# Cross-attention: the products with ones spread over two slots, the score tiles in other places, and another order in the prologue

## What was changed

The product with ones over one sum of three slots was one call of eight matmuls in one slot; now each of its halves (`e` = 0 and 1) has a slot of its own, in two neighbouring slots of three. In each slot the second score tile, which stood between the two halves of the scores, stands behind them, next to the third. The places of the inversions and of the output parts in the slots move accordingly. In the prologue VectorE normalises each unit right after its statistics, ScalarE's square roots follow in fixed places, and the score tiles are computed from the third unit on, one or two behind each matmul of the query projection, instead of four behind each group of four matmuls from the second unit on.

```diff
--- before.py
+++ after.py
@@ -27,17 +27,19 @@
 AHEAD = 8
 PROBS = 4
 SUMS = SLOTS // 3
-INVERT_AT = [(2, 3), (3, 1), (3, 3), (4, 1)]
+INVERT_AT = [(3, 3), (4, 0), (4, 2), (4, 3)]
 ROWS_SLOT = 10
 OUT_PARTS = 4
 OUT_COLS = HIDDEN // OUT_PARTS
-OUT_AT = [(0, 9), (1, 0), (1, 1), (1, 3)]
+OUT_AT = [(0, 10), (1, 1), (1, 3), (1, 4)]
 DIVIDE_AT = 1
 TOKENS = BATCH * QUERIES
 
 UNIT_TILES = [1, 3, 4, 4, 4]
 UNIT_AT = [sum(UNIT_TILES[:u]) for u in range(len(UNIT_TILES))]
 UNITS = len(UNIT_TILES)
+TILES_FROM_UNIT = 2
+STD_AFTER = [("q", 0, 3), ("x", 1, 3), ("q", 1, 0), ("q", 1, 1)]
 LN_TILES = sum(UNIT_TILES)
 FILL_BANKS = [0, 1, 2, 3, 5]
 CONSTS = 10
@@ -294,18 +296,19 @@
                                           skip_group_check=True, tile_position=(0, ROW * r))
             mm.then_inc(pv_done, 1)
 
-        def add_denominators(pe, b, j):
-
-            pe.wait_ge(summed, 2 * (SUMS * b + j) + 2)
-            if j == 0:
+        def add_denominators(pe, b, j, e):
+
+            if e == 0:
+                pe.wait_ge(summed, 2 * (SUMS * b + j) + 2)
+            if j == 0 and e == 0:
                 wait_over(pe, den_taken, BLOCKS * b)
-            for e in range(2):
-                for r in range(TILES_R):
-                    own_q = sums[0:LANES, j % 2, r, :].rearrange("p (g e q) -> p g e q", g=BLOCKS, e=2)[:, :, e, :]
-                    mm = nc.tensor.matmul(den[ROW * r:ROW * (r + 1), :, :], ones[0:LANES, e, :], own_q,
-                                          start=(j == 0 and e == 0), stop=(j == SUMS - 1 and e == 1),
-                                          skip_group_check=True, tile_position=(0, ROW * r))
-            mm.then_inc(den_done, 1)
+            for r in range(TILES_R):
+                own_q = sums[0:LANES, j % 2, r, :].rearrange("p (g e q) -> p g e q", g=BLOCKS, e=2)[:, :, e, :]
+                mm = nc.tensor.matmul(den[ROW * r:ROW * (r + 1), :, :], ones[0:LANES, e, :], own_q,
+                                      start=(j == 0 and e == 0), stop=(j == SUMS - 1 and e == 1),
+                                      skip_group_check=True, tile_position=(0, ROW * r))
+            if e == 1:
+                mm.then_inc(den_done, 1)
 
 
 
@@ -567,7 +570,6 @@
                                     ).then_inc(mask_added, 1)
             for u in range(1, UNITS):
                 statistics(u)
-            for u in range(1, UNITS):
                 normalise(u)
             dve.wait_ge(consts, CONSTS)
             for unit in FIRST_TILES[0:MAX_TILES]:
@@ -611,9 +613,8 @@
                                          scale=ln_weights[:, 0, c:c + 1]).then_inc(drained, 1)
                 else:
                     nc.scalar.copy(qT[:, c, PAIR_Q * UNIT_AT[u]:PAIR_Q * UNIT_AT[u] + w], src).then_inc(drained, 1)
-                    if (u, c) == (0, BLOCKS - 1):
-                        for later_unit in range(1, UNITS):
-                            std(later_unit)
+                if (kind, u, c) in STD_AFTER:
+                    std(STD_AFTER.index((kind, u, c)) + 1)
             act.wait_ge(consts, CONSTS)
             spread_rows(act, 0)
             act.wait_ge(mask_added, 2)
@@ -651,11 +652,11 @@
                 for h in range(BLOCKS):
                     mm = nc.tensor.matmul(bank, wqT[:, h, 128 * c:128 * (c + 1)], xT[u % 2][:, h, 0:w],
                                           start=(h == 0), stop=(h == BLOCKS - 1))
-                mm.then_inc(filled, 1)
-                if u > 0:
-                    for unit in FIRST_TILES[tile:tile + 4]:
+                    if h == BLOCKS - 1:
+                        mm.then_inc(filled, 1)
+                    for unit in FIRST_TILES[tile:tile + (h + 5) // 4] if u >= TILES_FROM_UNIT else ():
                         score_tile(pe, unit)
-                    tile += 4
+                        tile += 1
             pe.wait_ge(drained, FILLS)
             pe.wait_ge(consts, CONSTS)
             turn_rows(pe, ("rows", 0))
@@ -666,16 +667,14 @@
                     if tiles:
                         score_tile(pe, tiles[0])
                     begin_scores(pe, b, k)
-                    score_blocks(pe, b, k, (0, 1))
+                    score_blocks(pe, b, k, range(BLOCKS))
                     if tiles:
                         score_tile(pe, tiles[1])
-                    score_blocks(pe, b, k, (2, 3))
-                    if tiles:
                         score_tile(pe, tiles[2])
-                    if k >= 5 and k % 3 == 2:
-                        add_denominators(pe, b, k // 3 - 1)
-                    elif k == 2 and b > 0:
-                        add_denominators(pe, b - 1, SUMS - 1)
+                    if k >= 5 and k % 3 != 1:
+                        add_denominators(pe, b, (k - 5) // 3, (k - 5) % 3)
+                    elif k in (0, 2, 3) and b > 0:
+                        add_denominators(pe, b - 1, (k + SLOTS - 5) // 3, (k + SLOTS - 5) % 3)
                     if k > 0:
                         times_values(pe, b, k - 1)
                     elif b > 0:
@@ -689,7 +688,9 @@
                             project_out(pe, unit)
             pe.wait_ge(exped, BATCH * SLOTS)
             times_values(pe, end, SLOTS - 1)
-            add_denominators(pe, end, SUMS - 1)
+            add_denominators(pe, end, SUMS - 2, 1)
+            for e in range(2):
+                add_denominators(pe, end, SUMS - 1, e)
             for part in range(OUT_PARTS):
                 project_out(pe, ("out", BATCH // 2 - 1, part))
```

## What the kernel has to compute

```python
mu, var = mean(x), var(x)                       # over the hidden axis
xn = (x - mu) * rsqrt(var + 1e-5) * gamma + beta
Q = split_heads(xn @ Wq.T)                      # 32 x 32 x 56 x 16
K = V = split_heads(ctx)                        # 32 x 32 x 1500 x 16
scores = einsum('bhsd,bhtd->bhst', Q, K) * 16 ** -0.5
scores = where(mask, scores, -inf)
probs = softmax(scores)
attn = einsum('bhst,bhtd->bhsd', probs, V)      # joined to 32 x 56 x 512
return x + attn @ Wout.T
```

## Baseline

| | |
|---|---|
| time, median of 3 runs (lowest to highest) | 1595.49 us (1591.05 to 1601.37) |
| the profiled execution: its time, its span | 1601.01 us, 1599.3 us |
| TensorE (PE) busy, share of the span | 1432.5 us, 90% |
| VectorE (DVE) | 1074.8 us, 67% |
| GpSimd (POOL) | 1121.6 us, 70% |
| ScalarE (ACT) | 753.0 us, 47% |
| granted TensorE clock, mean over the span, share of full speed | 0.967 |
| score tiles, TensorE (L237), 1536 | 528.1 us busy |
| scores, TensorE (L276) | 517.6 us busy |
| product with values, TensorE (L291) | 382.1 us busy |
| product with ones, TensorE (L305) | 124.1 us busy |
| exponential, ScalarE (L359), 384 | 673.7 us busy, 1754 ns each |
| DMA | 224.94 MB, 141 GB/s over the span |

### Profiler output for the unedited kernel

The page is one execution under the profiler, slowest core; times in us unless marked ns, Lnnn a source line. Parts: engine busy times, 40 slices in busy tenths (PEclk is TensorE's granted clock), DMA queues, the critical chain, the costliest instruction groups (busy, mean ns, idle before and its releaser), DMA issues.

```text
span 1599.3 us, 66930 instructions
## 1 busy us (share of the span) xinstructions
PE 1432.5 (90%) x30464; PEld 1057.1 (66%) x30464; DVE 1074.8 (67%) x3356; ACT 753.0 (47%) x623; POOL 1121.6 (70%) x403
## 2 busy tenths in 40 slices
PE   4878989899999999999998999999998999999886
PEld 3335667667676666767676766767676676767675
DVE  6334767677777677777776767777777777777730
ACT  1123545455555445454554544555554544555553
POOL 1002768787877687877777777787777878777786
PEclk7887999999999899999999989999999999999999
DMA  9101444444444444443435444444444444444320
GB/s 292 54 0 64 154 159 152 148 151 149 147 143 150 151 163 140 154 156 142 160 127 174 153 138 146 152 147 141 151 165 165 152 146 161 150 154 145 132 90 7
DMA packets 39164, 224.94 MB, mean 141 GB/s; under 512 B 4546, under 2 KB 4578, under 8 KB 26882
## 3 DMA queue, kind: packets, MB, share of 16 engines
q1 hardware_dynamic: 38882, 220.68, 40.8%
HBM read 216.90 MB, written 3.77 MB: 138 GB/s over the span
## 4 chain that ended last, share of the span: by engine, by line
PE 71%; ACT 15%; DVE 8%; issue 5%; DMA 1%; SPq 0%; POOL 0%; ACTq 0%; POOLq 0%; DVEq 0%
PE ps L276 21%; PE ps L237 15%; ACT probs L359 14%; PE ps L291 14%; PE ps L305 7%; DVE masked L324 6%; PE ps L268 5%; PE ps L253 4%; PE ps L652 4%; DVE den_inv L348 1%; ACT sums L610 1%; DMA probs<-in_x 1%; DVE stats L540 0%; DVE tile_max L324 0%; ACTq L358 0%
## 5 line engine op out<-in xcount | busy, mean ns | idle before, releaser
L324 DVE CUSTOM_DVE_ANT_0 masked<-ps,mask_tile 112x500 bf16<-112x500 f32 x1536 | 978.3, 672 | 438.8 <-PE ps L237 422.9
L359 ACT ACTIVATE probs<-ps,mask_bias 125x1792 f32<-125x1792 f32 x384 | 673.7, 1754 | 712.3 <-PE ps L276 712.2
L405 POOL TENSOR_TENSOR sums<-probs 125x1792 f32<-125x1792 f32 x128 | 512.1, 4001 | 439.2 <-ACT probs L359 439.2
L237 PE MATMUL ps<-kT,qdb 32*112 32x500 bf16 x1536 | 528.1, 415 | 45.6 <-DVE tile_max L324 31.6
L276 PE MATMUL ps<-qd,kT 32*125 32x112 f32 x12288 | 517.6, 278 | 10.3 <-issue 10.3
L409 POOL TENSOR_TENSOR sums<-sums,probs 125x1792 f32<-125x1792 f32 x128 | 510.3, 3986 | 14.6 <-ACT probs L359 5.3
L276 PEld LDWEIGHTS ps<-qd,kT 32*125 32x125 f32 x12288 | 497.1, 186 | 12.3 <-issue 11.2
L291 PE MATMUL ps<-probs,v 125*32 125x112 f32 x12288 | 382.1, 264 | 4.6 <-issue 4.3
L291 PEld LDWEIGHTS ps<-probs,v 125*32 125x32 f32 x12288 | 301.5, 111 | 81.3 <-issue 64.9
L237 PEld LDWEIGHTS ps<-kT,qdb 32*112 32x112 bf16 x1536 | 162.4, 124 | 183.5 <-DVE tile_max L324 129.1
L268 PE MATMUL ps<-max_rows,ones_row 4*125 4x448 bf16 x1536 | 177.2, 397 | 72.5 <-ACT probs L359 71.3
(11 more groups left out here) (45 smaller groups left out, 246.1 us busy)
## 6 DMA issues: line engine op xcount, KB each, us to landing
kT<-in_kt SPq DMA_DIRECT2D x96, 1000.0 KB, 6.4
v<-in_ctx SPq DMA_DIRECT2D x96, 1000.0 KB
mask_tile<-mask_add SPq DMA_DIRECT2D x32, 328.1 KB, 15.3
x_res<-in_x SPq DMA_DIRECT2D x16, 224.0 KB, 15.8
out<-result SPq DMA_DIRECT2D x16, 224.0 KB, 15.5
probs<-in_x SPq DMA_DIRECT2D x14, 224.0 KB, 8.8
v<-in_wq_t SPq DMA_DIRECT2D x1, 1024.0 KB, 5.6
woutT<-in_wout_t SPq DMA_DIRECT2D x1, 1024.0 KB, 20.6
```

The costliest lines, as they stand in the source:

```text
L237: nc.tensor.matmul(bank[0:PAIR_Q, 0:KEYS], qdb[rows, b % 2, g, :], keys, start=True, stop=True).then_inc(ring_filled, 1)
L324: nc.vector.tensor_tensor_reduce(out=masked[0:PAIR_Q, t % 2, :], in0=bank[0:PAIR_Q, 0:KEYS], in1=mask_tile[0:PAIR_Q, b % 2, KEYS * c:KEYS ...
L359: nc.scalar.activation(probs[0:LANES, k % PROBS], ps[0:LANES, 0:TILES_R, 0:BANK_Q], ACT.Exp, bias=mask_bias[0:LANES, n:n + 1], scale=SCALE ...
L405: nc.gpsimd.tensor_tensor(total, probs[0:LANES, slot % PROBS], probs[0:LANES, (slot + 1) % PROBS], ALU.add).then_inc(summed, 1)
```

## Measured

The kernel now needs 3.6% less time.

The kernel after took 1540.23 us (median of 4 runs, 1527.55 to 1544.01) against 1595.42 us before (4 runs, 1591.05 to 1601.37). The ratio is 0.9638, with a 95% interval of 0.9573 to 0.9702: 55 us less.

The account below looks back on a forecast made before the run. The prediction took TensorE as nearly full (90% busy) but waiting for the exponential in a ring through the score banks. From 1595 us it took off 58 for the loop and 12 for the prologue: 1525 us, range 1498 to 1563.

Parts of the forecast that it names:

- the two terms of the sum: Loop and prologue: the change was to save 58 us in the loop and 12 us in the prologue.
- ring of score banks and exponential: Loop: score banks stay held from first write until ScalarE's read; a tile inside makes it 3.70 us, without one 3.23.
- an ordinary slot could fall by up to 0.47 us: Loop slots with only scores, tiles and values: taking the tile out of the ring saves at most 0.47 us.
- The forecast for them, about 3.4 us: Loop slots without output part or row transpose: near 3.4 us, where they alternated between about 3.5 and 3.75 us.
- Slots with an output part or the row transpose stay bound by TensorE's own work at about 4 us and gain almost nothing: Loop slots with this extra work: TensorE's work sets their time, about 4 us, so almost no gain.
- the 58 us of the loop: Loop: 0.15 us saved in each slot, over 384 slots, 58 us.
- strongest rival: Loop: tiles behind scores wait for two banks, VectorE starves, 0.1 us more each slot, 1620 us; slower given 0.03.
- waits that can go: Loop, as a check: TensorE's 65 us waiting for the exponential and part of 113 us for VectorE's tile reads.
- The split of the product with ones: Loop: 0.6 us in one slot of three becomes 0.3 us in two, filling waits for the exponential; work stays 124 us.
- The prologue, forecast 12 us: Prologue: earlier transposes and spread tiles, 19 us, counted as 12 for a late mask tile and low clock.
- The earlier transposes: Prologue: the second unit's transposes start up to 10 us earlier, its tiles being normalised straight after their statistics.
- the spread tiles: Prologue: fourteen groups of four tiles take 30 us waiting for VectorE; spread between matmuls, an estimated 21 us.

## Looking back

### Why the prediction was right, and where its terms were not

The forecast was 1525 us with a range of 1498 to 1563, and the kernel took 1540.23 us. The time fell into the range by luck in part, since the two terms of the sum erred in opposite directions: the loop was to give 58 us (0.15 us for each slot) and gave 27 (55 less the prologue's 28) to 34 (between the traces' first and last exponentials), 0.07 to 0.09 us for each slot; the prologue was to give 12 us and gave 28.

**The main cause.** Two things made the kernel 55 us faster. First, the second score tile left the ring of score banks and exponential. With that move alone the kernel took 1570.56 us against 1596.80, 26 us less, and the loop from first to last exponential fell by 34.7 us, which is all that it fell by under the whole change (34.0). Where the product with ones was split already, which alone gave 1582.08 us, the tile's move gave 14 us more (1568.13 with both and the old prologue): the two overlap. Second, the prologue: with the old prologue put back the changed kernel took 1568.13 us in place of 1540.23, 28 us more.

**The ring.** The prediction said that the tile in the middle of the scores lengthened the ring from 3.23 to 3.70 us, and that an ordinary slot could fall by up to 0.47 us. This was right in mechanism: ScalarE's idle time between two exponentials fell to 1.48 us, and such slots now take 3.24 to 3.32 us, where they took 3.43 to 3.75. The forecast for them, about 3.4 us, was even too high. But the 3.70 us were read from a slot in which the tile also waited 0.24 us for VectorE, inside the ring. Most slots without the product with ones took 3.43 us before, so the tile's place alone costs 0.19 us of ring, and the rest up to about 0.5 us is that wait, in the slots behind a product with ones.

**The step that failed: "Slots with an output part or the row transpose stay bound by TensorE's own work at about 4 us and gain almost nothing", and with it the 58 us of the loop.** The slots around the transpose did not stay, they grew. The distance of exponentials over the slot with the transpose went from 3.94 to 4.76 us in odd batches, and over the slot that now holds both the transpose and an output part from 3.88 to 5.81 us. VectorE's reduction of the maxima comes between two tile reads there, so the third tile waits 0.5 to 0.7 us for its bank; before, half of the scores filled that time, and now they are already written. The output part, about 1.1 us of TensorE, came on top, and 0.62 us left the slot in which it had stood. By the medians this is 2.1 us more in each pair of batches, 32 us in all, and the loop fell 24 to 31 us short of its forecast. The three output parts of odd batches, each moved by a slot, did stay as forecast: the four distances that they touch sum to 15.7 us before and 15.9 after. With the first part back in the slot before the transpose the kernel took 1520.33 us, 20 us less than after. By the medians 8 us of this are the third tile's wait, which then is gone (the two distances sum to 8.66 instead of 9.19 us); the rest goes along with the granted clock, which in the kernel after fell over this distance in three of 14 even batches and with the part moved in none. That the waits are what brings the clock down there was not tested.

The prediction named as its strongest rival that tiles behind the scores wait for the two banks. Those waits came: the tiles' matmuls waited 43.8 us for VectorE in the loop, where it had been 21.6 us. They did not set the time of ordinary slots, but they did in the slot with the transpose. The prediction also took 65 us of waits for the exponential and a part of 113 us of waits for VectorE as waits that can go: the first fell to 6 us, the second rose to 135.

**The split of the product with ones.** It was to fill waits for the exponential, and counted in the 58 us. Alone it gains (1582.08 against 1596.80 us, loop 21 us shorter): the slots behind a product with ones fell from 3.75 to 3.43 us, as the tile in the ring no longer waits for VectorE there. The whole product takes 0.78 us of a slot and a half 0.40 us, where 0.6 and 0.3 were forecast. On top of the tile's move it gains nothing that was resolved (loop 1407.2 us with both, 1405.8 with the tile alone). What came with it in the change is the output part's move into the transpose's slot.

**The prologue, forecast 12 us, measured 28.** The earlier transposes were forecast at up to 10 us and came 8.3 us earlier; with the late normalisation put back the first exponential came 8.6 us later. The mis-sized term was the spread tiles, taken at 9 us and then cut for a late mask tile and a low clock. With the tiles put back into groups of five the first exponential came 20.3 us later and the kernel took 1556.46 us. At full clock a block of the projection with five tiles takes 5.96 us in groups and 5.21 us spread, 9 us over the twelve blocks. That is the forecast's number, though the spread tiles take about 26 us beside the projection (5.21 less 3.0 us, twelve times) and not the 21 it was worked out from. The other 11 us go along with the clock, a reason for more gain and not for less. In groups TensorE waits 0.78 us for VectorE at the third tile of most groups and the granted clock is 0.83 between 40 and 100 us; spread, it is 1.00. The first tile read of VectorE did start late (at 39.01 us, about 0.5 us later behind its tile than the next ones), but TensorE did not wait for it; that the mask tile was the reason is not shown.

### What to carry to other kernels

Where a buffer goes round between two engines, count what stands in program order between the first write and the last: work put there lengthens the ring even if its engine has idle time elsewhere, and a move out of it pays (26 us here for one tile in each slot, 14 us where the product with ones had been split before). Read such a ring from several slots: one slot can hold another wait beside it, as 3.70 us against a median of 3.43 did here. But slack that was there hid other waits; when a slot gets tight, look again at each slot with extra work, and don't put two extras into one (8 us here by the medians of the slots, 20 us by the kernels' times). And short waits of TensorE are to be priced with the clock that they cost, not only with their own length: the same tiles in groups cost 20 us more than spread between matmuls, 9 of them at full clock.

### What was not expected of the hardware

TensorE stops now and then for 1 to 3 us with nothing in the profile that it waits for ("issue"), mostly between the exponentials of slots 8 and 10, in the kernel before as in all others. In the kernel after, a matmul behind such a stop, and the stretches around it:

```profile
895.80 0.43 PE L239 MATMUL ps<-kT,qdb 32*112 32x500 bf16 x2 [1.94 <-issue]
```

```profile
892.00:896.00 4.00, 2.06 (x48) 1.50 (x40) 1.46 (x6) 2.29 (x2) 3.92 (x2) 1.00 0.44 151
896.00:900.00 4.00, 4.00 (x82) 3.50 (x80) 2.87 (x9) 0.00 (x0) 1.43 (x1) 0.70 0.34 139
900.00:904.00 4.00, 3.60 (x48) 2.11 (x47) 1.97 (x6) 2.57 (x5) 1.63 (x1) 0.50 0.31 133
```

TensorE was busy 2.06 of the 4 us from 892 us on, and the granted clock was 0.70 and 0.50 in the next two stretches. The number of stops does not tell the time of a kernel: the traces before and after have 7 each of 0.9 us or more from 100 us on, and the faster kernel with the output part in slot 9 has 9. The mean clock goes along with the time of a run: of the four runs of the kernel after, the one at a mean clock of 0.983 took 1527.55 us, the three at 0.971 to 0.974 took 1538.26 to 1544.01. What the stops are was not tested.

A score tile on 32 rows between whole-array matmuls takes more of TensorE's time than its matmul is long. At full clock a further projection matmul comes every 0.375 us ((3.27 - 1.02) / 6, from rows of eight and of two of them), so a pair takes 0.75 us, but a pair with a tile takes 1.30 us, 0.55 us for a tile whose matmul is 0.42 us long. The Trainium skill, page "TensorEngine Tiling (Array Packing)", section "Tiling Modes", says that a change of the tiling mode drains TensorE; the 0.13 us by which the tile's place costs more than its matmul's length agree with it, and no run here separates the drain from the wait of the next matmul.
